# State space stage: one scan over both halves of a group, and all projections through one PSUM bank

**Profiler page.** The page is one execution under the profiler, slowest core; times in us unless marked ns, Lnnn a source line. Parts: engine busy times, 40 slices in busy tenths (PEclk is TensorE's granted clock), DMA queues, the critical chain, the costliest instruction groups (busy, mean ns, idle before and its releaser), DMA issues. The chain is left out here.

```text
span 2338.7 us, 27223 instructions
## 1 busy us (share of the span) xinstructions
PE 1841.1 (79%) x8349; PEld 661.6 (28%) x8349; DVE 1915.3 (82%) x3076; ACT 1222.2 (52%) x1742; POOL 1170.2 (50%) x1121
## 2 busy tenths in 40 slices
PE   4684687887888888787887558468998999999996
PEld 4672122222222222222221347312222222222222
DVE  6432699999999999999999753469999899899991
ACT  0222555566565555556554012106776777677774
POOL 2571777777767777887868047422201401320101
PEclk9996787777878787777786579758999999899998
DMA  6112422233332322233330301220020020020000
GB/s 162 35 51 63 103 56 50 62 72 73 73 67 61 73 62 48 57 70 73 73 73 1 108 24 51 62 76 21 19 79 25 18 88 19 18 87 25 19 20 13
DMA packets 117711, 130.40 MB, mean 56 GB/s; under 512 B 30990, under 2 KB 66626, under 8 KB 117570
## 3 DMA queue, kind: packets, MB, share of 16 engines
q1 hardware_dynamic: 94054, 115.16, 21.0%
q0 software_dynamic: 5120, 10.50, 1.6%
q10 hardware_dynamic: 18396, 3.03, 0.8%
HBM read 67.68 MB, written 24.64 MB: 39 GB/s over the span
## 5 line engine op out<-in xcount | busy, mean ns | idle before, releaser
L829 POOL TENSOR_TENSOR mamba_dBu<-mamba_u_rep,mamba_Bs 128x1024 f32<-128x1024 f32 x256 | 600.0, 2354 | 177.3 <-DVE mamba_hs L1184 173.5
L1864 DVE TENSOR_REDUCE tail_top<-tail_ps_m 128x1 f32<-128x512 f32 x1024 | 638.1, 683 | 57.2 <-PE tail_ps_m L1748 50.4
L1625 ACT ACTIVATE tail_pT<-tail_ps_s 128x1024 f32<-128x1024 f32 x512 | 505.0, 1022 | 234.2 <-PE tail_ps_s L1759 234.1
L950 ACT ACTIVATE mamba_psA<-mamba_dt_rep,weights_aneg 128x512 f32<-128x512 f32 x512 | 349.6, 688 | 437.5 <-DVE mamba_hs L1184 434.5
L1065 PE MATMUL mamba_psY<-mamba_hC,weights_sel_y 128*64 128x512 f32 x1024 | 362.8, 799 | 66.7 <-DVE mamba_hC L1193 66.7
L1748 PE MATMUL tail_ps_m<-tail_ks,tail_qs 48*128 48x512 bf16 x1024 | 349.1, 404 | 72.6 <-DVE tail_top L1864 35.0
L1184 DVE TENSOR_TENSOR_SCAN mamba_hs<-mamba_psA,mamba_dBu 128x512 f32<-128x512 f32 x256 | 298.5, 1208 | 38.8 <-POOL mamba_dBu L829 19.5
L1184 DVE TENSOR_TENSOR_SCAN mamba_hs<-mamba_psA,mamba_state,mamba_dBu 128x512 f32<-128x512 f32 x256 | 314.3, 1269 | 11.4 <-ACT mamba_psA L950 3.1
L1193 DVE TENSOR_TENSOR mamba_hC<-mamba_hs,mamba_psC 128x1024 f32<-128x1024 f32 x256 | 306.2, 1196 | 0.4 <-DVE mamba_hs L1184 0.4
L1759 PE MATMUL tail_ps_s<-tail_qs,tail_ks 51*128 51x512 bf16 x1024 | 295.7, 389 | 1.2 <-ACT tail_pT L1625 1.1
L1549 POOL CAST tail_peak_part<-tail_peak_row 16x128 bf16<-16x128 f32 x32 | 8.9, 280 | 539.8 <-DVEq L1877 539.8
(11 more groups left out here) (269 smaller groups left out, 2134.8 us busy)
## 6 DMA issues: line engine op xcount, KB each, us to landing
mamba_Bs<-b_rows SPq DMA_DIRECT2D x32, 1024.0 KB, 10.0
mamba_u_rep<-mamba_xc SPq DMA_DIRECT2D x64, 256.0 KB
mamba_dt_rep<-mamba_part SPq DMA_DIRECT2D x128, 128.0 KB, 2.3
moe_w<-in_L_ffn_W_dram SPq DMA_DIRECT2D x16, 512.0 KB, 9.1
q_rows<-tail_part SPq DMA_DIRECT2D x24, 256.0 KB, 3.4
tail_qs<-q_rows SPq DMA_DIRECT2D x64, 96.0 KB, 2.5
tail_ks<-k_rows SPq DMA_DIRECT2D x64, 96.0 KB, 2.5
k_rows<-tail_part SPq DMA_DIRECT2D x18, 256.0 KB, 4.0
```

What stands on the lines that cost most here:

```text
L829: pool.tensor_tensor(dBu[:, g % B_RING], u_rep[:, k, 2 * h:2 * h + 2, :], Bs[:, k, p:p + 1, :].broadcast_to([P, 2, W]), ALU.mult).then_inc ...
L950: act.activation(psA[:, n % A_RING], dt_rep[:, u % 2, q], ACT.Exp, scale=aneg[:, layer(u), p, q:q + 1]).then_inc(s["dA"], 1)
L1625: act.activation(pT[:, t % 2, j, :], ps_s[:, j, :], ACT.Exp, scale=SCALE).then_inc(s["prob"], 1)
L1864: v.tensor_reduce(top[:, g % 2, j, q, c:c + 1], bank(("max", k, m)), AX.X, ALU.max).then_inc(s["read_v"], 1)
```

**Starting point.**

- Median of 3 runs: 2346.13 us (2345.51 to 2346.51)
- Profiled execution, its own time: 2340.6 us
- Span of the profile: 2338.7 us
- Granted TensorE clock, mean of the span: 0.842
- VectorE busy over the span: 1915.3 us (82%)
- TensorE busy over the span: 1841.1 us (79%)
- ScalarE busy over the span: 1222.2 us (52%)
- GpSimd busy over the span: 1170.2 us (50%)

**Reference program.**

```python
def mamba(x, in_w, cw, cb, xp_w, dtp_w, dtp_b, A_log, Dp, out_w):
    Bn, Ln, _ = x.shape
    xz = jnp.einsum('bld,ed->ble', x, in_w)
    xc, z = jnp.split(xz, 2, axis=-1)
    xp = jnp.pad(xc, ((0, 0), (D_CONV - 1, 0), (0, 0)))
    xc = sum((xp[:, k:k + Ln, :] * cw[:, k] for k in range(D_CONV))) + cb
    xc = jax.nn.silu(xc)
    dbl = jnp.einsum('ble,re->blr', xc, xp_w)
    dt, Bm, Cm = jnp.split(dbl, [DT_RANK, DT_RANK + D_STATE], axis=-1)
    dt = jax.nn.softplus(jnp.einsum('blr,er->ble', dt, dtp_w) + dtp_b)
    A = -jnp.exp(A_log)
    dA = jnp.exp(dt[..., None] * A)
    dBu = (dt * xc)[..., None] * Bm[:, :, None, :]

    def step(h, inp):
        dA_t, dBu_t, C_t = inp
        h = dA_t * h + dBu_t
        y = jnp.einsum('ben,bn->be', h, C_t)
        return (h, y)
    ...
    y = ys.transpose(1, 0, 2) + xc * Dp
    y = y * jax.nn.silu(z)
    return jnp.einsum('ble,de->bld', y, out_w)
for i in range(N_LAYERS):
    h = layernorm(x, ln_w[i], ln_b[i])
    h = mamba(h, ...)
    x = h + x
return layernorm(x, norm_f_w, norm_f_b)
...
x = L0_attn_x
x = x + 0.5 * _L0_ffn_ref(_layernorm(x, axis=-1), ...)
x = x + _L0_attn_ref(_layernorm(x, axis=-1), ...)
x = x + 0.5 * _L0_ffn_ref(_layernorm(x, axis=-1), ...)
x = x + 0.5 * _L1_ffn_ref(_layernorm(x, axis=-1), ...)
x = x + _L1_attn_ref(_layernorm(x, axis=-1), ...)
x = x + 0.5 * _L1_ffn_ref(_layernorm(x, axis=-1), ...)
```

**Patch.** VectorE scans both halves of a group in one instruction of 1024 columns. The decay of the first token of the second half is zero (written once), which restarts the recurrence; for second chunks, ScalarE adds the decayed saved state to that token of dBu (carry), with a small decay of its own (first_decay). Decays take two pairs of banks instead of three single ones; there are three buffers of states instead of two. All projections use one bank, and each half of the convolution is copied out by ScalarE (copy_conv) before one silu over both halves. The spread copy of B has one buffer, loaded in two parts. The gate comes behind the product with C, the skip term one slot later, and the output projection at slot 4 instead of 6. The diff, without its first hunk of empty lines:

```diff
--- before.py
+++ after.py
@@ -647,7 +650,10 @@
     TAPPED = HALVES * TAPS
-    A_RING, B_RING, H_RING, Y_RING = 3, 3, 2, 3
+    A_RING, B_RING, H_RING, Y_RING = 2, 3, 3, 3
+    PARTS = 2
+    EACH = PAIRS // PARTS
+    USES = GROUPS // PARTS
 
@@ -696,6 +702,7 @@
         hT = mem.sb("hT", [P, 2, HALO + CHUNKS * W])
+        xr = mem.sb("xr", [P, HALVES, W])
         xc = mem.sb("xc", [P, HALVES, W])
@@ -704,21 +711,23 @@
         u_rep = mem.sb("u_rep", [P, 2, 2 * HALVES, W])
-        Bs = mem.sb("Bs", [P, 2, PAIRS, W])
+        Bs = mem.sb("Bs", [P, PAIRS, W])
         yz = mem.sb("yz", [P, HALVES, W])
...
         state = mem.sb("state", [P, GROUPS, 2])
-        psA = mem.ps("psA", [P, A_RING, W])
+        first_decay = mem.sb("first_decay", [P, PAIRS, HALVES])
+        psA = mem.ps("psA", [P, A_RING, 2, W])
         psC = mem.ps("psC", [P, 1, W])
         psY = mem.ps("psY", [P, HALVES, W])
-        pro = mem.ps("pro", [P, 2, W])
-        names = ("own zero_pad aggr8 guess8 rstd8 norm8 last8 aggr guess pool_own rstd hn hT_mm hT conv xc dbl_mm dbl dt_mm v_read e_exp e_ln "
-                 "m square base dt u z_mm z z_silu b_stored dA dBu scan saved C_mm hC y_mm yz diag out_mm r").split()
+        pro = mem.ps("pro", [P, W])
+        names = ("own zero_pad aggr8 guess8 rstd8 norm8 last8 aggr guess pool_own rstd hn hT_mm hT conv conv_out xc dbl_mm dbl dt_mm v_read e_exp e_ln "
+                 "m square base dt u z_mm z z_silu b_stored dA dBu zeroed first_decay carried scan saved C_mm hC y_mm yz diag out_mm r").split()
         s = {n: mem.sem(n) for n in names}
-        b_landed, x_landed = ([mem.sem(f"{n}{k}_landed") for k in range(2)] for n in ("b", "x"))
+        b_landed = [mem.sem(f"b{k}_landed") for k in range(PARTS)]
+        x_landed = [mem.sem(f"x{k}_landed") for k in range(2)]
         dt_landed = [[mem.sem(f"dt{k}{h}_landed") for h in range(HALVES)] for k in range(2)]
@@ -728,9 +737,15 @@
         def _(sp):
+            def spread(u, part):
+                rows = slice(EACH * part, EACH * part + EACH)
+                for r in range(2):
+                    sp.dma_start(Bs[64 * r:64 * r + 64, rows],
+                                 b_rows[u:u + 1, rows, r, :].broadcast_to([64, EACH, W])).then_inc(b_landed[part], 16)
+
             for u in range(UNITS):
                 k, n = u % 2, u // 2 + 1
-                sp.wait_ge(s["xc"], HALVES * (u + 1))
+                sp.wait_ge(s["xc"], u + 1)
                 if u >= 2:
@@ -740,17 +755,22 @@
                 sp.wait_ge(s["b_stored"], 16 * (u + 1))
-                for r in range(2):
-                    sp.dma_start(Bs[64 * r:64 * r + 64, k],
-                                 b_rows[u:u + 1, :, r, :].broadcast_to([64, PAIRS, W])).then_inc(b_landed[k], 16)
+                if u:
+                    sp.wait_ge(s["dBu"], GROUPS * (u - 1) + USES)
+                spread(u, 0)
                 if u >= 2:
                     sp.wait_ge(s["dA"], 2 * GROUPS * (u - 1))
+                    if chunk(u):
+                        sp.wait_ge(s["first_decay"], HALVES * (u // 2))
                 for h in range(HALVES):
...
                                          dt[64 * q:64 * q + 64, h]).then_inc(dt_landed[k][h], 16)
+                if u:
+                    sp.wait_ge(s["dBu"], GROUPS * u)
+                spread(u, 1)
 
@@ -822,12 +842,12 @@
                     weigh(u, i)
-                if i == 0:
-                    pool.wait_ge(b_landed[k], 32 * n)
+                if i % USES == 0:
+                    pool.wait_ge(b_landed[i // USES], 32 * (u + 1))
                 if g >= B_RING:
-                    pool.wait_ge(s["scan"], 2 * (g - B_RING + 1))
+                    pool.wait_ge(s["scan"], g - B_RING + 1)
                 pool.tensor_tensor(dBu[:, g % B_RING], u_rep[:, k, 2 * h:2 * h + 2, :],
-                                   Bs[:, k, p:p + 1, :].broadcast_to([P, 2, W]), ALU.mult).then_inc(s["dBu"], 1)
+                                   Bs[:, p:p + 1, :].broadcast_to([P, 2, W]), ALU.mult).then_inc(s["dBu"], 1)
 
@@ -886,17 +906,20 @@
                 act.wait_ge(s["hT_mm"], u + 1)
-                act.activation(hT[:, b, HALO + W * c:HALO + W * c + W], pro[:, 0], ACT.Identity, scale=lnw[:, l, 0:1],
+                act.activation(hT[:, b, HALO + W * c:HALO + W * c + W], pro[:], ACT.Identity, scale=lnw[:, l, 0:1],
                                bias=lnw[:, l, 1:2]).then_inc(s["hT"], 1)
+
+            def copy_conv(u, h):
+                act.wait_ge(s["conv"], HALVES * u + h + 1)
+                act.activation(xr[:, h], pro[:], ACT.Identity, bias=cb[:, layer(u), h:h + 1]).then_inc(s["conv_out"], 1)
 
...
                 if u < UNITS:
+                    act.wait_ge(s["conv_out"], HALVES * (u + 1))
                     act.wait_ge(s["diag"], u)
...
                         act.wait_ge(x_landed[(u - 1) % 2], 64 * ((u - 1) // 2 + 1))
-                    for h in range(HALVES):
-                        act.wait_ge(s["conv"], HALVES * u + h + 1)
-                        act.activation(xc[:, h], pro[:, 1 - h], ACT.Silu, bias=cb[:, layer(u), h:h + 1]).then_inc(s["xc"], 1)
+                    act.activation(xc[:], xr[:], ACT.Silu).then_inc(s["xc"], 1)
                 if of_z:
@@ -907,16 +930,15 @@
                     act.wait_ge(s["b_stored"], 16 * (u - 1))
-                act.activation(dblS[:, u % 2], pro[0:ROWS, 0], ACT.Copy).then_inc(s["dbl"], 1)
-
-            def softplus_parts(u):
+                act.activation(dblS[:, u % 2], pro[0:ROWS], ACT.Copy).then_inc(s["dbl"], 1)
+
+            def softplus_part(u, h):
                 l = layer(u)
-                for h in range(HALVES if u else 0):
+                if u:
                     act.wait_ge(dt_landed[(u - 1) % 2][h], 64 * ((u - 1) // 2 + 1))
-                for h in range(HALVES):
-                    act.wait_ge(s["dt_mm"], HALVES * u + h + 1)
-                    act.activation(over[:, h], pro[:, h], ACT.Relu, bias=dtb[:, l, h:h + 1])
-                    act.activation(e_sp[:, h], pro[:, h], ACT.Abs, bias=dtb[:, l, h:h + 1]).then_inc(s["v_read"], 1)
+                act.wait_ge(s["dt_mm"], HALVES * u + h + 1)
+                act.activation(over[:, h], pro[:], ACT.Relu, bias=dtb[:, l, h:h + 1])
+                act.activation(e_sp[:, h], pro[:], ACT.Abs, bias=dtb[:, l, h:h + 1]).then_inc(s["v_read"], 1)
 
@@ -931,46 +953,67 @@
 
-            def copy_z(u):
+            def copy_z(u, h):
                 if u >= 2:
                     act.wait_ge(s["yz"], u - 1)
-                for h in range(HALVES):
-                    act.wait_ge(s["z_mm"], HALVES * u + h + 1)
-                    act.activation(zz[:, u % 2, h], pro[:, h], ACT.Copy).then_inc(s["z"], 1)
+                act.wait_ge(s["z_mm"], HALVES * u + h + 1)
+                act.activation(zz[:, u % 2, h], pro[:], ACT.Copy).then_inc(s["z"], 1)
 
...
                     act.wait_ge(dt_landed[u % 2][i], 64 * (u // 2 + 1))
+                    if chunk(u):
+                        if i == 0:
+                            act.wait_ge(s["carried"], GROUPS * (u // 2))
+                        q = 2 * i + 1
+                        act.activation(first_decay[:, :, i], aneg[:, layer(u), :, q], ACT.Exp,
+                                       scale=dt_rep[:, u % 2, q, 0:1]).then_inc(s["first_decay"], 1)
+                if g >= A_RING:
+                    act.wait_ge(s["scan"], g - A_RING + 1)
                 for j in range(2):
-                    n = 2 * g + j
-                    if n >= A_RING:
-                        act.wait_ge(s["scan"], n - A_RING + 1)
                     q = 2 * h + j
-                    act.activation(psA[:, n % A_RING], dt_rep[:, u % 2, q], ACT.Exp,
+                    act.activation(psA[:, g % A_RING, j, j:W], dt_rep[:, u % 2, q, j:W], ACT.Exp,
                                    scale=aneg[:, layer(u), p, q:q + 1]).then_inc(s["dA"], 1)
 
+            def carry(g):
+
+                u, i, p, h = at(g)
+                if chunk(u):
+                    act.wait_ge(s["first_decay"], HALVES * (u // 2) + h + 1)
+                    act.wait_ge(s["saved"], saves(g - GROUPS))
+                    act.wait_ge(s["dBu"], g + 1)
+                    token = dBu[:, g % B_RING, 1, 0:1]
+                    act.activation(token, first_decay[:, p, h:h + 1], ACT.Identity, scale=state[:, i, 1:2],
+                                   bias=token).then_inc(s["carried"], 1)
+
             def save(g):
-                act.wait_ge(s["scan"], 2 * g + 2)
+                act.wait_ge(s["scan"], g + 1)
                 act.activation(state[:, g % GROUPS], hs[:, g % H_RING, :, W - 1], ACT.Copy).then_inc(s["saved"], 1)
...
             copy_hT(0)
+            for h in range(HALVES):
+                copy_conv(0, h)
             silus(0, False)
             copy_dbl(0)
-            softplus_parts(0)
+            for h in range(HALVES):
+                softplus_part(0, h)
             softplus_logs(0)
             square(0)
```

(131 more changed lines are left out.)

**After the run.** The kernel now needs 2.3% more time.

The changed kernel takes 2400.48 us (2393.43 to 2404.41, three runs) against 2346.13 us before: slower by 2.3%, ratio 1.0228, 95% interval 1.0189 to 1.0266. The predicted gain of 34 us is a loss of 54 us.

A forecast was written before the change was run, and what follows sets the result against it. VectorE was taken to bound the state space stage; 26 us from joined scans plus 20 us of waits minus 12 us taken back gave 34 us saved, so 2312 us was predicted, range 2292 to 2338 us.

The forecast's parts named there:

- predicted gain of 34 us: Whole kernel: 26 us from joined scans plus 20 us of waits minus 12 us taken back, all on VectorE's path.
- VectorE bounds the stage: State space stage: VectorE sets the pace, its steady pattern being two half scans and one product with C.
- the idle time of the other engines as room: State space stage: ScalarE waits 393 us for scans to free decay buffers, so its added copies and carries have room.
- predicted to save 26 us: VectorE's scans: joining 512 half scans into 256 saves 128 x 0.07 + 128 x 0.13, about 26 us.
- Of the waits, 20 us: VectorE's waits at the gate (12.1 us) and for the state copy (10.8 us): 20 us counted as gained.
- The gate's wait for TensorE: VectorE's gate, moved behind a product: its 12.1 us wait for TensorE should nearly vanish.
- The wait behind the state copy: VectorE's wait for the state copy: a third state buffer should remove its 10.8 us.
- the 12 us allowed for what is taken back: Ahead of scans and at the start: both decays needed first, the carry, one projection bank's slower start; 12 us lost.
- The rival that was named: TensorE's C spreads: 1 us late at four in each of 16 units, 64 us lost, about 2364 us; slower, chance 0.09.

**Why the prediction was wrong.**

The main cause of the loss is an order that makes ScalarE wait for a late TensorE. The change moved the skip term and one held-over sum of states on TensorE into the slot directly ahead of the second part of the second convolution half, behind TensorE's wait for the product with C. It also put ScalarE's copy of that half (new, since there is one projection bank) ahead of the decays of group 5. With these two places put back, and with the joined scan, the carry, the coarser decay ring, the single buffer of B and the single projection bank all kept, the kernel went from 1.0228 to 0.9973 of the kernel before, 2338.05 us: 2.5% of it, some 60 us, hung on the order.

Of the two, TensorE's is the larger. With its order alone put back the kernel took 2355.50 us (1.0038); with the copy alone moved behind the decays, 2378.99 us (1.0153). Put back alone, they return 1.90% and 0.75% of the kernel before; together 2.55%. With the copy alone moved, VectorE's idle time ahead of the scans fell from 115.2 to 44.7 us, but ahead of the product with C it rose from 13.2 to 50.3 us: TensorE's output projection stands behind the late convolution and its copy, and the spread of C stands behind that (the product waited 3.28 us in the unit whose timeline was read).

Point by point:

- That VectorE bounds the stage was right. In the changed kernel and the four variants of it with the joined scan and decays in PSUM its busy time was 1888 to 1891 us, while the medians went from 2338 to 2400 us: the difference is its idle time. What was wrong was to take the idle time of the other engines as room.
- The joined scan was predicted to save 26 us. It saved 612.8 - 592.2 = 20.6 us of busy time at the scans. One joined scan takes 2282 ns from zero and 2345 ns with a state, where I had 2.26 and 2.32 us. The mechanism held, the term was 5 us too large. All of VectorE's busy time fell by 25.1 us.
- Of the waits, 20 us were to go. The gate's wait for TensorE, 12.1 us in the stage, is gone but for 2.9 us at the last unit, as predicted. The wait behind the state copy was 10.8 us and is 12.9 us in the changed kernel: the third buffer did not help, since the state copy stood in ScalarE's order behind the same wait. With the order put back it is 2.6 us.
- The step that failed is the 12 us allowed for what is taken back (both decays before a scan, the carry, a slower start by the one bank), on the ground that ScalarE, which waited 393 us for scans, had room. Its added work was indeed small (1222.2 to 1268.1 us busy). But an engine that runs in a fixed order has room only for work that is ready. The copy of the second convolution half was not ready for up to 8.2 us. In the unit whose timeline was read ScalarE stood 8.03 us before it and VectorE then idled 3.66 us, so the decays behind it had only 4.4 us to spare. TensorE had also become slower there: the matmuls of the moved skip term took 836 ns in the mean, 630 ns before the change, and 645 ns with TensorE's order alone put back. In the same unit the granted clock was 0.66 from 747 to 752 us, so part of that stretch ran at 1.2 GHz and not at 2.4. In place of the 12 us the profiles, over their whole spans, show about 100 us: VectorE's idle time grew by 65.0 us ahead of the scans, by 12.8 us ahead of the product with C (0.4 to 13.2) and by 22.6 us ahead of the softplus parts (25.9 to 48.5), and fell by 11.9 us (14.8 to 2.9) at the gate. That makes 88.5 of the 88.8 us by which its idle time grew (25.1 us less busy in a span 63.7 us longer).
- The rival that was named had TensorE's lateness strike through the spread of C, at 2364 us (2346 - 26 - 20 + 64: its 64 us stand in place of the 12, not beside them). TensorE was late, but the way was another: scans waited 28.2 us for decays and 46.4 us for carries, and the idle time ahead of the products is 13.2 us in all, 1.6 of it put down to C. The time was above even the rival's, which named the engine rightly and the path wrongly. Its path was there behind the other: it showed when the copy alone was moved, with the 50.3 us ahead of the product with C.
- The new parts of the scan did not make the loss. Without the carry the kernel took 2391.48 us (1.0199), since most of the wait moved to the decays (28.2 to 56.0 us). With the old scans and the old ring of three decays, but the new projections, it took 2395.14 us (1.0218), the same loss. But nor did they bring a gain under that order: against that last kernel the changed one has VectorE 23.5 us less busy and 46.7 us longer idle ahead of the scans.

The gain of the joined scan is not visible even with the order put back, where 0.27% is left. A cost of the new projections is still there: in the interval of the softplus logs, between products 9 and 10 of a unit counted from 0, that kernel takes 7.2 us, the kernel before 5.3 us, and 16 x 1.9 is 30 us. ScalarE waits there for the parts that TensorE now hands over half by half, and VectorE for ScalarE's logarithm (18.1 us in the stage) and for its carries and state copies (7.5 us). It is not the joined scan's: with the old scans and the new projections VectorE waits 20.9 us for that logarithm, in the kernel before 1.7 us. Whether the one bank makes it, or the later slots that B, C, dt and z have with it, was not tried. Nor was the joined scan measured with two projection banks: with its decays in SBUF it took 2659.31 us, but there the scans themselves had become longer (median 3380 ns and not 2283).

**What to carry to other kernels.**

When a buffer is taken away, go through each engine's order and ask of every wait that it brings what stands behind it in that order; the idle share of the engine says nothing on it. Then ask what the partner does before it signals: here TensorE's new order (in one unit 3.64 us of skip term and 1.94 us of sums ahead of the handover) was worth 1.9% of the time, and leaving out the carry 0.3%. And when idle time is booked to a new instruction, look at what that instruction itself stood behind: of the 46 us "behind the carry", 28 us were still there, under another name, when the carry was gone.

**What the runs showed of the hardware.**

A scan of 1024 columns with its decays in PSUM, from zero, takes 2283 ns (median; 2255 to 2292) while GpSimd multiplies from SBUF beside it. With its decays in SBUF, so that both of its inputs lie there, its median is 3380 ns and its longest 4430 ns; GpSimd's product, steady at 2353 ns (2337 to 2377), then took up to 4407 ns. The least time of the scan hardly differs, 2260 ns against 2255 ns, so it is the other engine and not the memory that costs. The kernel with its decays in SBUF took 13.4% longer than the kernel before; its scans were busy 864.7 us, those of the changed kernel 592.2 us.

The carry is one element on each of 128 partitions and takes ScalarE 375 ns (370 to 388), more than the state copy of two elements, 188 ns. The carry reads both its scale and its bias from SBUF, the copy neither. The Trainium skill, page "ScalarE: Activation LUTs", section "What ACT_TABLE_LOAD costs", puts an activation with immediate scale and bias at 186 ns and 0.833 ns per column, and each pointer operand at about 93 ns more. That makes 373 ns for the carry and 188 ns for the copy, an estimate from that page, and the trace agrees.
